# Routing shares normalised at the sums, routing steps in a new order, constant matmuls placed at the change of stages

## The diff under test

The 64 shares are written to the table as plain exponentials, without the division by the sum of the eight chosen ones and without the mask (a share is read only by the experts that were chosen). The reciprocals of all tiles are computed once between the stages, and each addition of expert results to `x1` multiplies by them. From the softmax of a tile to its index sum it was five steps and is four. `expert_tok` gets a second buffer, `xe` 24 buffers where it had 22, and the constant matmuls leave the steps of the first stage and stand at its last steps and between the stages.

```diff
-XRING = 22
+XRING = 24
...
-SPIN = 2
...
+SPIN_RANK = (6, 2)
+SPIN_INDEX = (0, 4, 0, 28)
...
-            for s in range(-2, TILES + 4):
+            for s in range(-3, TILES + 2):
```

GpSimd's step:

```diff
             def step(s, ok):
-                if ok(-2) and s >= 0:
-                    rstd1_of(s + 2)
                 if ok(0):
...
-                if ok(1):
-                    rstd2_of(s - 1)
...
+                if ok(-3) and s >= -1:
+                    rstd1_of(s + 3)
+                if ok(0):
+                    rstd2_of(s)
```

```diff
-                if ro:
-                    dve.wait_ge(topsum_ready, t2 + 1)
-                    dve.reciprocal(p_toprec[:, a2:a2 + 1], p_topsum[:, a2:a2 + 1]).then_inc(toprec_ready, 1)
-                if sl:
-                    dve.wait_ge(lexp_ready, t2 + 1)
-                    dve.wait_ge(chosen_ready, t2 + 1)
-                    dve.wait_ge(toprec_ready, t2 + 1)
-                    dma_reused(dve, row_stored, t2, RING)
-                    dve.scalar_tensor_tensor(row[:, r2, D:ROW], lexp[:, a2, :], p_toprec[:, a2:a2 + 1],
-                                             chosen[:, a2, :], ALU.mult, ALU.mult).then_inc(shares_ready, 1)
```

and those between the stages, in the expert stage and at the end:

```diff
+            dve.tensor_tensor(e_top[:, :, :], p_top[:, :, :], p_top[:, :, 0:1].broadcast_to([P, TILES, TOPK]), ALU.subtract
+                              ).then_inc(below_ready, 1)
...
+            dve.wait_ge(below_ready, 1)
+            dve.tensor_tensor(e_top[:, :, :], e_top[:, :, :], rstd2[:, :].unsqueeze(2).broadcast_to([P, TILES, TOPK]), ALU.mult
+                              ).then_inc(scaled_ready, 1)
...
+            dve.wait_ge(e_top_ready, 1)
+            dve.reduce_sum(e_sum[:, :], e_top[:, :, :], axis=AX.X).then_inc(e_sum_ready, 1)
+            dve.wait_ge(e_sum_ready, 1)
+            dve.reciprocal(p_toprec[:, :], e_sum[:, :]).then_inc(toprec_ready, 1)
+            dve.wait_ge(toprec_ready, 1)
...
-                    dve.tensor_tensor(x1[:, t, :], comb_ps(t % 2), x1[:, t, :], ALU.add).then_inc(comb_added, 1)
+                    dve.scalar_tensor_tensor(x1[:, t, :], comb_ps(t % 2), p_toprec[:, t:t + 1], x1[:, t, :], ALU.mult, ALU.add
+                                             ).then_inc(comb_added, 1)
...
-                if ok(3) and s - 3 < HOT:
-                    e = s - 3
-                    dve.wait_ge(high_ready, e + 1)
-                    reused(dve, parts_ready, e, 1)
-                    dve.tensor_tensor(rest_ps, ye_ps(e), ye_parts[:, e, 0, :], ALU.subtract).then_inc(rest_ready, 1)
                 if ok(2):
                     e, a = s - 2, (s - 2) % 2
                     dve.wait_ge(hT_ready, e + 1)
                     reused(dve, ye_ready, e, 2)
                     dve.tensor_copy(hT[:, a, :], hT_ps).then_inc(hT_copied, 1)
+                if ok(3) and s - 3 < HOT:
+                    e = s - 3
+                    dve.wait_ge(high_ready, e + 1)
+                    reused(dve, parts_ready, e, 1)
+                    dve.tensor_tensor(rest_ps, ye_ps(e), ye_parts[:, e, 0, :], ALU.subtract).then_inc(rest_ready, 1)
...
-            for c in range(LAST):
-                x1_part = x1[:, c * w:(c + 1) * w, :]
-                dve.wait_ge(last_loaded[0][c], 16)
-                if c == 0:
-                    dve.wait_ge(comb_added, TILES)
-                dve.tensor_tensor(x1_part, x1_part, last[0][:, c * w:(c + 1) * w, :], ALU.add).then_inc(last_half, 1)
-            for c in range(LAST):
-                x1_part = x1[:, c * w:(c + 1) * w, :]
-                dve.wait_ge(last_loaded[1][c], 16)
-                dve.wait_ge(last_half, c + 1)
-                dve.tensor_tensor(x1_part, x1_part, last[1][:, c * w:(c + 1) * w, :], ALU.add).then_inc(last_added, 1)
+            for n in range(SUMS):
+                for t in range(TILES):
+                    dve.wait_ge(last_loaded[n][t // w], 16)
+                    if n == 0:
+                        dve.wait_ge(comb_added, t + 1)
+                    else:
+                        dve.wait_ge(last_half, t + 1)
+                    dve.scalar_tensor_tensor(x1[:, t, :], last[n][:, t, :], p_toprec[:, t:t + 1], x1[:, t, :],
+                                             ALU.mult, ALU.add).then_inc(last_half if n == 0 else last_added, 1)
```

ScalarE:

```diff
-                if ok(0):
-                    t, a = s, s % 2
+                if ok(-1):
+                    t, a = s + 1, (s + 1) % 2
                     act.wait_ge(sbias_ready, t + 1)
                     reused(act, mix_ready, t, 2)
                     reused(act, srec_ready, t, 2)
...
                                        ACT.Exp, bias=sbias[:, a, n:n + 1], accum_out=ssum[:, a, n:n + 1]
                                        ).then_inc(probs_ready, 1)
                 if ok(1):
-                    t, a = s - 1, (s - 1) % 2
+                    t, a, r = s - 1, (s - 1) % 2, (s - 1) % RING
+                    act.wait_ge(lbias_ready, t + 1)
+                    dma_reused(act, row_stored, t, RING)
+                    act.activation(row[:, r, D:ROW], logits_ps(a), ACT.Exp, bias=lbias[:, a:a + 1],
+                                   scale=rstd2[:, t:t + 1]).then_inc(shares_ready, 1)
+                if ok(0):
+                    t, a = s, s % 2
                     act.wait_ge(xnT_ready, t + 1)
                     reused(act, logits_ready, t, 2)
                     act.activation(xnT[:, a, :], xnT_ps(a), ACT.Copy).then_inc(xnT_copied, 1)
-                if ok(2):
-                    t, a = s - 2, (s - 2) % 2
-                    act.wait_ge(lbias_ready, t + 1)
-                    reused(act, shares_ready, t, 2)
-                    act.activation(e_top[:, a, :], p_top[:, a, :], ACT.Exp, bias=lbias[:, a:a + 1],
-                                   scale=rstd2[:, a:a + 1], accum_out=p_topsum[:, a:a + 1]).then_inc(topsum_ready, 1)
-                    act.activation(lexp[:, a, :], logits_ps(a), ACT.Exp, bias=lbias[:, a:a + 1],
-                                   scale=rstd2[:, a:a + 1]).then_inc(lexp_ready, 1)
-                if ok(-2):
-                    t, a = s + 2, (s + 2) % 2
+                if ok(-3):
+                    t, a = s + 3, (s + 3) % 2
                     act.wait_ge(shift1_ready, t + 1)
                     reused(act, scores_ready, t, 2, DC)
                     act.activation(xn[:, a, :], tok_sb[:, t, 0:D], ACT.Identity, scale=rstd1[:, a:a + 1],
                                    bias=shift1[:, a:a + 1]).then_inc(xn_ready, 1)
-                if ok(3):
-                    t = s - 3
+                if ok(1):
+                    t = s - 1
                     act.wait_ge(expert_hot_ready, t + 1)
-                    if t >= 1:
-                        act.wait_ge(index_summed, t)
-                    act.activation(expert_tok[:, :, :], expert_hot[:, :, :], ACT.Copy, scale=token_no[:, t:t + 1]
+                    reused(act, index_summed, t, 2)
+                    act.activation(expert_tok[:, t % 2, :, :], expert_hot[:, :, :], ACT.Copy, scale=token_no[:, t:t + 1]
                                    ).then_inc(expert_tok_ready, 1)
-                if ok(1):
-                    t, a, r = s - 1, (s - 1) % 2, (s - 1) % RING
+                if ok(0):
+                    t, a, r = s, s % 2, s % RING
                     act.wait_ge(shift2_ready, t + 1)
                     dma_reused(act, row_stored, t, RING)
-                    act.activation(row[:, r, 0:D], x1[:, t, :], ACT.Identity, scale=rstd2[:, a:a + 1],
+                    act.activation(row[:, r, 0:D], x1[:, t, :], ACT.Identity, scale=rstd2[:, t:t + 1],
                                    bias=shift2[:, a:a + 1]).then_inc(row_ready, 1)
-            steps(step, {3: lambda: act.wait_ge(const_ready, CONSTS)})
+            steps(step, {1: lambda: act.wait_ge(const_ready, CONSTS)})
+            act.wait_ge(scaled_ready, 1)
+            act.activation(e_top[:, :, :], e_top[:, :, :], ACT.Exp).then_inc(e_top_ready, 1)
```

TensorE:

```diff
-                    mm = pe.matmul(index_ps, slot_hot[:, a, :, k], expert_tok[:, :, k],
+                    mm = pe.matmul(index_ps, slot_hot[:, a, :, k], expert_tok[:, a, :, k],
...
-                if ok(1):
-                    mix(s - 1)
-                if ok(3):
-                    rank(s - 3)
-                if ok(-1):
-                    scores(s + 1, 0)
-                    scores(s + 1, 1)
-                if ok(1):
-                    spin(SPIN)
-                    if s == 1:
+                if ok(0):
+                    mix(s)
+                if ok(1):
+                    rank(s - 1)
+                if ok(-2):
+                    scores(s + 2, 0)
+                if s >= TILES:
+                    spin_late(SPIN_RANK[s - TILES])
+                if ok(0):
+                    if s == 0:
                         pe.wait_ge(const_ready, CONSTS)
-                    turn(s - 1)
-                if ok(4):
-                    index_add(s - 4)
-                if ok(1):
-                    logits(s - 1)
-                if ok(0):
```

(74 more changed lines are left out.)

92 lines of the change are left out of this document (42 added, 50 removed).

## What the kernel has to compute

```python
# x, ctx: (32, 64, 256)
scaled = einsum('bsd,bse->bde', layernorm(x), ctx) / sqrt(256)
x = x + einsum('bde,bse->bsd', softmax(scaled, axis=1), ctx)
xf = layernorm(x).reshape(-1, 256)
probs = softmax(xf @ router_weight)          # (2048, 64)
topw, topi = top_k(probs, 8)
topw = topw / topw.sum(axis=-1, keepdims=True)
# each expert gathers the tokens that chose it (at most CAP of them) into xe[e]
h = silu(xe @ gate_proj) * (xe @ up_proj)    # inner size 96
ye = h @ down_proj
x = x + sum over the token's 8 experts of topw * ye
```

## The kernel as it stood

| | before |
|---|---|
| median of 3 runs | 313.47 us |
| profiled execution, its own time | 312.44 us |
| span of the profiled execution | 310.6 us |
| TensorE matmuls busy | 251.6 us (81%) |
| VectorE busy | 174.8 us (56%) |
| ScalarE busy | 139.9 us (45%) |
| GpSimd busy | 203.7 us (66%) |
| start of the first gather | 100.88 us |
| start of the last scatter | 289.73 us |

### Profiler output for the unedited kernel

How to read it: one execution, slowest core, us unless ns; L and a number is a source line. 1 busy time by engine, 2 the same in 40 slices (tenths; PEclk the granted TensorE clock), 3 DMA queues, 4 the chain that set the end, 5 groups by cost and what they waited for, 6 DMA issues and landing times.

```text
span 310.6 us, 5886 instructions
## 1 busy us (share of the span) xinstructions
PE 251.6 (81%) x1753; PEld 194.2 (63%) x1753; DVE 174.8 (56%) x534; ACT 139.9 (45%) x446; POOL 203.7 (66%) x263
## 2 busy tenths in 40 slices
PE   8678999999984499989999999998697998991000
PEld 4345665666543386768888988887586876780000
DVE  1769999999966046664444444442343424420093
ACT  3479898989854346653323333323232333330000
POOL 7365766667441777558868877888788888876300
PEclk9999999999975569999999999999999999998555
DMA  7997676975441358767677777777756555554799
GB/s 236 381 354 258 216 248 205 348 239 164 142 151 46 107 158 243 220 177 161 136 176 140 156 160 155 177 160 174 161 110 151 100 86 96 94 74 53 143 384 332
DMA packets 32542, 56.45 MB, mean 182 GB/s; under 512 B 3840, under 2 KB 19200, under 8 KB 32512
## 3 DMA queue, kind: packets, MB, share of 16 engines
q1 hardware_dynamic: 21952, 38.77, 38.7%
q0 software_dynamic: 10560, 17.31, 29.9%
HBM read 39.91 MB, written 16.15 MB: 181 GB/s over the span
## 4 chain that ended last, share of the span: by engine, by line
PE 39%; DVE 19%; issue 13%; DMA 13%; POOL 7%; ACT 6%; SPq 1%; DVEq 0%; POOLq 0%; ACTq 0%
PE ps L845 13%; PE ps L833 8%; PE ps L811 8%; DMA xe<-table,index 6%; DMA sum<-probs,index 4%; DVE sbias L439 4%; PE ps L819 3%; ACT probs L617 3%; POOL sum L401 3%; POOL xe L390 3%; DVE slot_hot L498 3%; DMA wgu_sb<-sum 2%; PE ps L767 2%; PE ps L826 2%; DVE tok_sb L453 1%
## 5 line engine op out<-in xcount | busy, mean ns | idle before, releaser
L401 POOL DMA_INDIRECT sum<-probs,index x52 | 81.8, 1574 | 25.8 <-issue 14.0
L390 POOL DMA_INDIRECT xe<-table,index x64 | 63.6, 994 | 24.5 <-issue 16.2
L845 PE MATMUL ps<-tok_sb,token_hot 128*128 128x256 bf16 x576 | 70.7, 273 | 0.0
L845 PEld LDWEIGHTS ps<-tok_sb,token_hot 128*128 128x128 bf16 x576 | 56.4, 98 | 8.5
L833 PE MATMUL ps<-wgu_sb,xeT 128*128 128x192 f32 x256 | 54.5, 337 | 0.0
L670 ACT ACTIVATE probs<-ps 128x256 f32<-128x256 f32 x52 | 20.0, 384 | 73.3 <-PE ps L811 68.8
L571 DVE COPY hT<-ps 96x128 f32<-96x128 f32 x64 | 18.2, 285 | 51.1 <-PE ps L826 50.9
L833 PEld LDWEIGHTS ps<-wgu_sb,xeT 128*128 128x128 f32 x256 | 41.9, 197 | 0.1
L811 PE MATMUL ps<-wd_sb,hT 96*128 96x256 f32 x128 | 40.4, 397 | 1.5 <-DVE hT L571 0.5
L587 DVE SCALAR_TENSOR_TENSOR h<-ps,xe,sg 128x96 f32<-128x96 f32 x64 | 20.1, 315 | 35.9 <-ACT sg L684 35.9
L819 PE MATMUL ps<-ident,xe 128*128 128x128 f32 x128 | 26.6, 290 | 13.4 <-DMA xe<-table,index 13.2
(11 more groups left out here) (91 smaller groups left out, 376.6 us busy)
## 6 DMA issues: line engine op xcount, KB each, us to landing
wgu_sb<-in_wgu SPq DMA_DIRECT2D x32, 384.0 KB, 3.8
tok_sb<-in_tok SPq DMA_DIRECT2D x16, 384.0 KB, 5.3
wd_sb<-in_wd SPq DMA_DIRECT2D x32, 192.0 KB, 4.5
sum<-zeros SPq DMA_DIRECT2D x2, 2176.0 KB, 11.0
wgu_sb<-sum SPq DMA_DIRECT2D x16, 256.0 KB, 5.6
table<-row SPq DMA_DIRECT2D x16, 160.0 KB, 1.8
out_x<-tok_sb SPq DMA_DIRECT2D x8, 256.0 KB, 4.5
xe<-table,index POOLq DMA_INDIRECT x64, 3.0
```

The lines of the kernel that those rows point to most:

```text
L390: pool.indirect_dma_start(xe[:, r, :], None, table, bass.IndirectOffsetOnAxis(ap=index[:, e:e + 1], axis=0)).then_inc(gathered[r], 16)
L401: pool.indirect_dma_start(sums[n], bass.IndirectOffsetOnAxis(ap=index[:, e:e + 1], axis=0), ye[:, k % YRING, :], None, compute_op=ALU.add) ...
L845: mm = pe.matmul(comb_ps(t % 2), token_hot[:, t % 2, k // PARTS, :], ye_parts[:, k // PARTS, k % PARTS, :], start=(k == 0), stop=(k == HOT ...
```

## Expected

VectorE was taken to pace the attention stage, and GpSimd's queue of gathers and scatters to run almost gapless in the expert stage. Attention 2, tail 3, experts 4, less 0.5 for closing sums: 8.5 us gained, so 305 us, between 300 and 311.

## Timing with the edit

The kernel now needs 2.8% less time.

The kernel after took 307.35 us (median of four runs: 302.16, 305.61, 309.08 and 309.32), the kernel before 313.17 us (310.27 to 314.04). The ratio is 0.9716, 95% interval 0.9644 to 0.9788. The ratios here and in the table of experiments leave out executions that count as disturbed, here the two at 309 us; by the medians of all four runs it is 0.981.

A forecast was written before the change was run, and what follows sets the result against it.

The forecast's parts named there:

- VectorE sets the pace, two operations less are worth 0.26 us a tile: Attention stage: a reciprocal and the product into `row` leave VectorE; tile from 5.06 to 4.9 us, about 2 us in all.
- The comparison for the experts becomes short away from vT: Attention stage: `expert_hot`, 0.76 us beside GpSimd's vT, should come nearer the 0.41 us it took in the tail.
- The ranks are waited for, 0.25 us: Attention stage: `max` on the ranks waits in the same step for `chosen` and the rank matmuls, costing 0.25 us.
- the split, the cast and the compare side by side: Attention stage: these operations, now back to back, cost 0.2 us more.
- The pipeline is two steps shorter, each index sum waited for the one buffer of `expert_tok`, the tail gives 3 us: Routing tail: fewer steps, no wait for one buffer, and TensorE had worked 3.54 of 6 us at half clock; 3 us gained.
- The expert stage gives 4 us: Expert stage: earlier first results and two gathers fewer left in GpSimd's nearly gapless queue gain 4 us.
- the two more buffers: Expert stage: two more gathers ahead fill about 2.2 of GpSimd's 4.92 us idle time, if results also come earlier.
- The 28 late spins: Before the experts: estimated at 6.9 us, they delay the first transposes by 2 to 3 us but return TensorE's clock.
- the earlier copy of hT: Expert stage: hT is copied sooner, one reason the first results should come earlier; no size of its own.
- The closing sums cost 0.5 us: End of the kernel: the closing sums, now 32 scaled additions, cost 0.5 us.
- The way to the other side: Attention stage: without four spins a tile TensorE loses its clock, tile over 6 us, kernel near 325 us; slower 0.11.

## Review

### Why the prediction was right, and where it missed

The prediction was 305 us (300 to 311), faster with a chance of 0.82. The median was 307.35 us, and all four executions lie in the range. The two profiles differ by 10.2 us where 8.5 us were forecast, the medians by 5.8 us. Part of the agreement is luck: one limit of the first stage was not in the sum, and nor was the spread of 7 us that came with TensorE's clock.

**The main cause.** The kernel is faster above all because a tile of the first stage takes 4.82 us in place of 5.06. With the first tiles that is 3.5 us in the profiled execution, and the 4.82 us stand in every profile of the new kernel that leaves the order, the normalisation and the step spins alone, whether the clock fell or not. The 16 tiles had two limits of the same length, 5.06 us: VectorE's work, and a loop through GpSimd and ScalarE (the scaling of the values, three operations for the second layer norm, the write of the row, the four exponentials of the next tile, their reciprocal). The move of the normalisation takes off the one and the new order the other. Each half was run alone: with the normalisation moved and the old order a tile stayed at 5.07 us (311.92 us, 0.997 of before), with the new order (and the new buffers and late spins) and the old normalisation it took 5.32 us (314.90 us, 1.007 of before), with both 4.82 us. That the loop is the second limit was shown by moving one activation of ScalarE, the write of the row, out of it: with the normalisation moved as well a tile fell to 4.95 us and the kernel to 309.69 us. That VectorE's work is the other limit is read from its 19.86 busy of 20 us; the write of the row moved with the normalisation left in place was not run.

What the fastest execution gains beyond that goes with the clock. It held the upper level (2.4 GHz) through the change of stages, its first gather started at 94.08 us in place of 100.88, and it took 302.16 us; the executions with a mean clock of 0.912 took 309 us, 4 us below the kernel before, about what the tiles alone give.

**"VectorE sets the pace, two operations less are worth 0.26 us a tile": the step that failed.** The engine was busy 19.86 of 20 us, and the prediction took that for the only limit. Taken off alone, the two operations gave nothing. The sum came out near because the same change also broke the loop, which the prediction does not mention: that was luck. It forecast 4.9 us a tile and 2 us over the stage; measured were 4.82 us, and 3.53 us up to the last maximum of the scores, 2.7 us of it in the last 12 tiles and 0.85 us in the first ones.

**"The comparison for the experts becomes short away from vT": right.** It took 0.42 us in place of 0.76, and GpSimd's scaling itself 0.61 in place of 0.98 us, now beside a maximum that VectorE reads from PSUM. The Trainium skill, page "SBUF — State Buffer", section "Who interferes with whom", states that a VectorE instruction with two SBUF inputs contends with a GpSimd instruction that reads SBUF, and that tensor_reduce never does on trn2. The trace agrees with both, 0.98 us beside the comparisons and 0.61 us beside the maximum.

**"The ranks are waited for, 0.25 us": right in kind and size**, 0.20 us. For the split, the cast and the compare side by side 0.2 us were put down; by the timelines it is about 0.1 us, since from the start of the cast to the next operation it is 0.21 us in place of 0.11.

**"The pipeline is two steps shorter, each index sum waited for the one buffer of `expert_tok`, the tail gives 3 us": the size was met in one execution, the reasons hold in part.** The tail, from the last maximum of the scores to the first gather, fell from 18.04 to 14.77 us, 3.27 us, in an execution that held its clock. In three profiles of related kernels whose clock fell and which had the late constant matmuls (with 22 buffers, with the four spins a step put back, with the normalisation put back) it was 17.98, 18.45 and 18.41 us, no shorter than before; with no late constant matmuls and the clock down as early it was 15.92 us, 2.1 us less than before. With the old order and the one buffer, the normalisation moved and a clock that fell only at about 93 us, it was 16.45 us. So both the shorter pipeline and the clock shorten the tail, and no run tells how the 3.27 us divide. From the maximum of the scores to the index sum of the same tile it is one step less, not two. And of the last three writes of `expert_tok` in the kernel before only one waited for the buffer, with ScalarE idle for 1.39 us; the two ahead of it waited for VectorE. The second buffer was not tried by itself.

**"The expert stage gives 4 us": near**, 3.71 us (1.11 and 2.60). That the two more buffers carry the second number is not shown: with 22 buffers the stretch of the scatters took 154.89 us against 152.48, but four other kernels with 24 buffers took 153.93 to 155.57 us. What shortens it in the profiled execution stays open. In the first number one term was mis-sized and one step failed. The 28 late spins were put at 6.9 us with a delay of 2 to 3 us; at full clock they took 4.73 us and delayed next to nothing: the first transposes began 3.50 us behind the first gather, before it was 3.35 us. And the earlier copy of hT did not speed the first twelve experts. It made a step longer, 1.94 us in place of 1.82, since the silu on ScalarE queued behind an activation that waits for the delayed subtraction; with the old order back the step was 1.82 us again. The kernel's time did not follow by an amount that can be measured (304.88 us, 303.35 to 308.29).

**"The closing sums cost 0.5 us"**: 0.31 us behind the last scatter.

**The way to the other side**, a lost clock in the attention stage and tiles of over 6 us, did not come about. From 25 to 84 us the granted clock was 1.00, and with the four spins a tile put back a tile took 4.96 us, 0.14 us more. The clock risk lay elsewhere: the executions range from 302.16 us at a mean clock of 0.946 to 309.32 us at 0.912, and so the medians differ by 5.8 us where the profiles, with the kernel after at its fastest, differ by 10.2. Only the fastest was profiled; that the slower ones lost the clock in the tail is read from the profiles of related kernels, where it fell at 84 to 93 us.

### What to carry to other kernels

An engine that is busy 99% of a stage may share its period with a loop through the other engines. Before you price work taken off it, follow one tile around the other in-order queues and add up the loop; if the sum is the same period, both have to be shortened. Here taking work off the busy engine alone gained nothing that can be measured, and the new order alone, with the two operations side by side, lost 0.7%. An operation moved forward in one in-order queue delays what it jumps over, so look at who waits for that one: here a copy made earlier held up the silu of the next expert. Spins on TensorE that stand ahead of real work cost more where the clock has already fallen: ten of them took 1.97 us at the upper level and 3.57 us at the lower, and the work behind them waits. And compare a change with more than one neighbour: a stretch that differs by 2.4 us between two profiles can differ by 2 us between kernels in which that stretch was not touched.

### What the runs showed of the hardware that was not expected

The clock of TensorE fell between 84 and 93 us in the profiles of the kernel before and of six variants, and held in two profiles, those of the kernel after and of the one with the subtraction into `rest` put back ahead of the copy of hT. How much TensorE worked just before does not tell the two apart: from 80 to 84 us it worked 3.20 of 4 us with the step spins and 3.28 with 22 buffers, where the clock then fell, and 2.76 in the kernel after, where it held. What starts the fall here stays open. The Trainium skill, page "TensorE: Matmul & The Clock Gate", section "Part 1: The HAM clock gate (the "warmup" mystery)", states for the rise of the clock at the start of a kernel that the number of matmuls still run at the low clock differs between executions of the same kernel. The kernel after differs by 7 us between executions, with their mean clock; that its falls vary for the same reason no run here shows.

GpSimd's multiplication of 128 by 256 fp32 elements took 0.61 us beside a VectorE reduction from PSUM, and 0.98 us beside two VectorE comparisons of SBUF operands; the second of those took 0.76 to 0.83 us in place of 0.42. In the kernel before 0.37 us of that lay in the loop of 5.06 us.
